# One exponential over both query halves in a two-layer transformer kernel's attention loop

## The chip, the cores and the metric

The program runs on all 8 cores of one Trainium2 chip, each core with a sequence of its own. The metric is the device time in microseconds of the slowest core, one launch for the whole network. Lower is better.

## What is computed

Two pre-layernorm transformer layers with residuals. Layer 0 is attention with rotary embedding and a mixture of 16 experts with a shared one; layer 1 is attention without rotary embedding and a feed-forward block with binarized weights. The change concerns only the attention of both layers:

```python
# x of one core: (2048, 1024); H = 16 heads of Dh = 64
attn = softmax(einsum('bhqd,bhkd->bhqk', q, k) / sqrt(Dh), axis=-1)
out  = einsum('bhqk,bhkd->bhqd', attn, v)
y    = x + out.transpose(0, 2, 1, 3).reshape(B, T, C) @ W_out + b_out
```

## The kernel before

The program is written out by hand as one list of instructions for each engine. `B.emit` appends an instruction to an engine's list and gives back a token (a semaphore and its value), and `B.wait` appends a wait on such a token, unless that engine has already waited for that value or a later one. The order in the lists is the order of the calls, and no scheduler changes it. Each engine takes its list strictly in order, so an instruction behind a wait waits too.

`attention` (L430) projects q, k and v, finds one bound for the scores (`norm_bound`, L609), runs the 16 heads (L503 to L505) and projects the output. Scores are computed transposed: keys on the 128 partitions, queries along the free axis. q has 2048 queries a head, which the code calls two halves `qh` of 1024. Keys are walked in `TC` = 16 chunks `kc` of 128.

`attn_pair` (L654) is one head. For each `kc`:

- `emit_st(qh, kc)` (L662) puts two 128x512 score matmuls (L668) of 64 rows into PSUM columns `qh*1024` to `qh*1024+1023`, so half 0 owns banks 0 and 1 and half 1 owns banks 2 and 3. Ahead of them TensorE waits for `stb_guard[qh]`, the token of the exponential that last read these two banks. Behind them ScalarE gets one exponential of 128x1024 (L676) with a bias column, which waits for this half's scores and writes bf16 into one of four 2 KB tiles `p_t[qh*2 + kc%2]`.
- `emit_pv(qh, kc-1)` (L681) multiplies the chunk before with v: two matmuls (L689) of 128 rows and 65 columns (64 of v and a column of ones, which sums the denominator) into PSUM banks 4 to 7.

```python
for kc in range(TC):
    emit_st(0, kc)
    emit_st(1, kc)
    if kc == 0 and pend is not None:
        self.attn_epilogue(*pend)
    if kc > 0:
        emit_pv(0, kc - 1)
        emit_pv(1, kc - 1)
emit_pv(0, TC - 1)
emit_pv(1, TC - 1)
```

`attn_epilogue` (L709) normalizes the head before and stands in the lists behind the first scores of the next head. For each half, VectorE takes the reciprocal of the denominators (L717) into PSUM banks 2 and 3, ScalarE copies it out (L720), TensorE spreads it over 64 partitions (L725), ScalarE copies that (L731), and VectorE multiplies (L738). The first reciprocal waits for the exponentials of the first scores, because it writes into half 1's score banks.

`norm_bound` also uses `p_t[0]` and `p_t[1]` as scratch, before the heads begin.

Of the kernel before, what the change touches and what calls it, by code (L numbers as in the profile page):

```python
# [9 lines left out]
AF = mybir.ActivationFunctionType  # L10
# [116 lines left out]
def ts(i, n=128):  # L127
    return slice(i * n, (i + 1) * n)


class Prog:
# [106 lines left out]
    def emit_phases(self):  # L238
        b, s = self.b, self
        dram = self.dram  # L240

        A_XLN = 0
        A_K = 32 * 1024
        A_V = 64 * 1024
        A_Q = A_V + TC * (H * (DH + 1)) * 2
        A_CS = A_Q + 32 * 1024
        A_STG = A_CS + 2 * 1024
        assert A_STG + 1024 <= s.arena_bytes, (A_STG, s.arena_bytes)
        s.xln = [s.av(A_XLN + i * 4096, 128, T) for i in range(DC)]
        s.k_fm = [s.av(A_K + i * 4096, 128, T) for i in range(DC)]  # L250
        s.v_tm = [s.av(A_V + i * 2 * H * (DH + 1), 128, H * (DH + 1)) for i in range(TC)]
        s.q_fm = [s.av(A_Q + i * 4096, 128, T) for i in range(DC)]
        s.cs_cos = s.av(A_CS, 128, TC * 32)
        s.cs_sin = s.av(A_CS + TC * 32 * 2, 128, TC * 32)
        s.stage = [s.av(A_STG + i * 512, 128, 256) for i in range(2)]
        s.ohx = s.av(0, 128, T)
        s.outh = [s.ohx] + s.q_fm[:DC - 1]
        s.p_t = [s.av(4 * 1024 + i * 2048, 128, 1024) for i in range(4)]
        s.recip_row = s.av(12 * 1024, 1, 1024)
        s.rbc = s.av(30 * 1024, 128, 1024)  # L260
        s.wout_sb = [s.av(14 * 1024 + i * 2048, 128, 1024) for i in range(DC)]
        s.xbf_st = [s.av(A_K + i * 1024, 128, 512) for i in range(2)]
        s.xsq_st = [s.av(A_K + 2048 + i * 1024, 128, 512) for i in range(2)]
        s.mr_row = s.av(A_K + 4096, 1, 512, F32)

        xt0 = b.emit("sync", lambda e: e.dma_start(
            out=s.x_all[:], in_=dram["xT"]), inc=s.LDX, by=16)
        x_toks = [xt0]
        b.wait("gpsimd", (s.SCONST, b.semval[s.SCONST]))
        ctok = b.emit("gpsimd", lambda e: e.dma_start(  # L270
            out=s.ident[:], in_=dram["ident"]), inc=s.SCONST, by=16)
        b.wait("sync", xt0)
        ctok2 = b.emit("sync", lambda e: e.dma_start(
            out=s.ident_f[:], in_=dram["ident"]), inc=s.LDX, by=16)
        s._idf_tok = ctok2
        b.emit("vector", lambda e: e.memset(s.ones[:], 1.0))
        b.emit("vector", lambda e: e.memset(s.ones_f[:], 1.0))
        b.drain("vector")
        for tok in x_toks:
            b.wait("vector", tok)  # L280
            b.wait("tensor", tok)
        b.wait("tensor", ctok)
        b.wait("vector", ctok)

        self.layernorm()
        if self.upto == "ln0":
            if self.dbg == "xln":
                self.dump(s.xln, 8, 512)
            self.store_x()
            b.replay()  # L290
            return

        self.attention(layer=0)
        if self.upto == "l0a":
            if self.dbg in ("qfm", "kfm", "outh"):
                dsrc = {"qfm": s.q_fm, "kfm": s.k_fm, "outh": s.outh}[self.dbg]
                self.dump(dsrc, 8, 2048)
            self.store_x()
            b.replay()
            return  # L300

        self.layernorm()
        if self.moe():
            return
        if self.upto in ("l0g", "l0r"):
            self.store_x()
            b.replay()
            return
        if self.upto == "l0s":
            self.store_x()  # L310
            b.replay()
            return
        if self.upto == "l0f":
            if self.dbg == "xlntm":
                self.dump(s.xln_tm, 8, 1024)
            elif self.dbg in (s.dbg_moe or {}):
                tl = [t if not callable(getattr(t, "ap", None)) else t[:] for t in s.dbg_moe[self.dbg]]
                self.dump(tl, len(tl), min(2048, tl[0].ap[-1][1]))
            self.store_x()
            b.replay()  # L320
            return

        self.layernorm()
        self.attention(layer=1)
        if self.upto == "l1a":
            self.store_x()
            b.replay()
            return

        self.layernorm()  # L330
        self.l1ffn()
        self.store_x()
        b.replay()
# [320 lines left out]
    def attn_pair(self, h, pend):  # L654
        b, s = self.b, self
        off = (h % 2) * 64
        qt = s.q_fm[h // 2]
        kt = s.k_fm[h // 2]
        ptoks = [None, None]
        etoks = [{}, {}]  # L660

        def emit_st(qh, kc):  # L662
            pss = self.PS[0:128, qh * 1024: qh * 1024 + 1024]
            b.wait("tensor", self.stb_guard.get(qh))
            tokS = None
            for half in range(2):
                tokS = b.emit("tensor", lambda e, pss=pss, kc=kc, half=half,
                              qh=qh: e.matmul(  # L668
                    pss[:, half * 512:(half + 1) * 512],
                    kt[off:off + 64, ts(kc)],  # L670
                    qt[off:off + 64, qh * 1024 + half * 512:qh * 1024 + (half + 1) * 512],
                    start=True, stop=True), inc=(s.TS if half == 1 else None))
            pi = qh * 2 + kc % 2
            b.wait("scalar", tokS)
            b.wait("scalar", self.pt_guard.get(pi))
            etok = b.emit("scalar", lambda e, pss=pss, pi=pi: e.activation(  # L676
                s.p_t[pi][:], pss, AF.Exp, bias=s.mneg_col[:]), inc=s.SS)
            self.stb_guard[qh] = etok
            etoks[qh][kc % 2] = etok

        def emit_pv(qh, kc):  # L681
            pvb = 2048 + qh * 1024
            pi = qh * 2 + kc % 2
            b.wait("tensor", etoks[qh][kc % 2])
            if kc == 0:
                b.wait("tensor", self.pv_guard.get(qh))
            for half in range(2):
                ptoks[qh] = b.emit("tensor", lambda e, kc=kc, half=half, pi=pi,
                              pvb=pvb: e.matmul(  # L689
                    self.PS[0:DH + 1, pvb + half * 512:pvb + (half + 1) * 512],  # L690
                    s.v_tm[kc][:, h * (DH + 1):(h + 1) * (DH + 1)],
                    s.p_t[pi][:, half * 512:(half + 1) * 512],
                    start=(kc == 0), stop=(kc == TC - 1)),
                    inc=(s.TS if half == 1 else None))
            self.pt_guard[pi] = ptoks[qh]

        for kc in range(TC):
            emit_st(0, kc)
            emit_st(1, kc)
            if kc == 0 and pend is not None:  # L700
                self.attn_epilogue(*pend)
            if kc > 0:
# [4 lines that stand above are left out]
        return (h, ptoks[0], ptoks[1])  # L707
# [869 lines left out]
```

How the kernel before makes its waits and increments, by code:

```python
    def emit(self, eng, fn, inc=None, by=1):  # L49
        self.seq[eng] += 1
        if inc is not None:
            self.semval[inc] += by
            val = self.semval[inc]
            sem = self.sems[inc]
            self.plan[eng].append(
                lambda e, fn=fn, sem=sem, by=by: fn(e).then_inc(sem, by))
            return (inc, val)
        self.plan[eng].append(fn)
        return None
# [1 line left out]
    def wait(self, eng, tok):  # L61
        if tok is None:
            return
        name, val = tok
        if self.hw.get((eng, name), 0) >= val:
            return
        self.hw[(eng, name)] = val
        sem = self.sems[name]
        self.seq[eng] += 1
        self.plan[eng].append(lambda e, sem=sem, val=val: e.wait_ge(sem, val))
```

## Time and profile before

| what | value |
|---|---|
| median of 2 runs | 7476.68 us (7466.37 to 7486.99) |
| the profiled execution's own time | 7465.18 us |
| its span on the slowest core (core 0) | 7463.6 us |
| spans of the 8 cores | 7417.6 to 7463.6 us |
| mean granted TensorE clock of the cores | 0.713 to 0.724 |
| TensorE matmul busy | 5213.5 us, 70% of the span |
| ScalarE busy | 2182.5 us, 29% |
| VectorE busy | 1826.7 us, 24% |
| chain that ended last: TensorE / VectorE / DMA / ScalarE | 62% / 13% / 12% / 6% |

The span reaches from the first to the last instruction of the slowest core; the launch's own time is 1.6 us longer. "Busy" of TensorE counts pipelined matmuls whose modelled ends overlap the next one's start, so a run of matmuls reads as 100% busy at either clock. The chain is followed back from the last instruction to whatever released each step, and its shares say what the time went through, averaged over stages with different limits. The granted clock is a share of full speed: 0.50 is 1.2 GHz and 1.00 is 2.4 GHz.

### The profile page before, as it was taken

How to read it: one execution, taken by the hardware profiler on the slowest of the kernel's cores; microseconds unless marked ns; L12 is line 12 of the kernel's file. 1: busy time of each engine (PE TensorE's matmuls, PEld its weight loads, DVE VectorE, ACT ScalarE, POOL GpSimd, SP SyncE). 2: the span in 40 equal slices, each digit the busy share in tenths (PEclk: the TensorE clock that was granted, in tenths of full speed). 3: DMA queues.
4: the chain of work that ended last, by engine and by line, in shares of the span. 5: the costliest groups of instructions: out<-in, count | busy, mean ns of one | idle time of the engine just before them, and what ended most of it. 6: DMA issues, size and time to landing. Idle time of an engine off the chain costs nothing.

```text
span 7463.6 us, 63716 instructions; the slowest of 8 cores (7417.6 to 7463.6 us)
## 1 busy us (share of the span) xinstructions
PE 5213.5 (70%) x23328; PEld 2341.7 (31%) x23468; DVE 1826.7 (24%) x2707; ACT 2182.5 (29%) x3687; POOL 227.5 (3%) x433
## 2 busy tenths in 40 slices
PE   2887777777366656777777777497777777645777
PEld 0542112112142224545455454262211211212323
DVE  4741221122533421121211212523121121420101
ACT  1254444443220001101011010235444444223432
POOL 0000000000000010000000000000000000000000
PEclk6985555556568888887888888595555555668988
DMA  1110000000013347646567473010000000011223
GB/s 46 25 18 6 0 0 0 0 0 0 1 23 57 59 62 128 121 78 121 98 108 132 77 130 74 9 27 12 0 0 0 0 0 0 0 16 27 51 36 97
DMA packets 59580, 306.60 MB, mean 41 GB/s; under 512 B 7536, under 2 KB 7936, under 8 KB 29456
## 3 DMA queue, kind: packets, MB, share of 16 engines
q0 software_dynamic: 57952, 285.67, 21.9%
q1 hardware_dynamic: 1328, 16.84, 0.6%
q8 instruction: 199, 3.26, 0.2%
q14 instruction: 101, 0.83, 0.0%
HBM read 579.65 MB, written 8.39 MB: 79 GB/s over the span
## 4 chain that ended last, share of the span: by engine, by line
PE 62%; DVE 13%; DMA 12%; ACT 6%; issue 5%; DVEq 1%; POOL 0%; ACTq 0%; POOLq 0%; PEldq 0%
PE ps L689 13%; PE ps L668 12%; DVE ps L717 6%; PE ps L540 4%; PE ps L1322 4%; DMA arena<-wu_s 4%; DMA arena<-wd_s 4%; PE ps L1121 3%; PE ps L1254 3%; PE ps L1181 3%; PE ps L1184 2%; PE ps L1385 2%; PE ps L1215 2%; DMA arena<-wsu_s 2%; PE ps L520 1%
## 5 line engine op out<-in xcount | busy, mean ns | idle before, releaser
L676 ACT ACTIVATE arena<-ps,mnegc 128x1024 bf16<-128x1024 f32 x1024 | 1088.8, 1110 | 787.1 <-PE ps L668 787.0
L689 PE MATMUL ps<-arena 128*65 128x512 bf16 x2048 | 968.9, 630 | 0.0
L668 PE MATMUL ps<-arena 64*128 64x512 bf16 x2048 | 954.3, 615 | 13.1 <-ACT arena L731 8.6
L717 DVE RECIPROCAL ps<-ps 1x1024 f32<-1x1024 f32 x64 | 419.8, 6560 | 1848.5 <-ACT arena L676 1739.6
L1181 PE MATMUL ps<-arena 128*128 128x256 bf16 x2048 | 518.1, 297 | 180.9 <-DMA arena<-wu_s 169.7
L1184 PE MATMUL ps<-arena 128*128 128x256 bf16 x2048 | 517.1, 297 | 0.9 <-issue 0.9
L725 PE MATMUL ps<-arena,one 1*64 1x512 bf16 x128 | 65.7, 614 | 628.6 <-ACT arena L720 628.6
L689 PEld LDWEIGHTS ps<-arena 128*65 128x65 bf16 x2048 | 282.9, 162 | 670.2 <-issue 669.9
L1322 PE MATMUL ps<-arena 128*128 128x512 bf16 x1001 | 316.5, 476 | 180.7 <-ACT arena L1311 177.5
L540 PE MATMUL ps<-wbuf,arena 128*128 128x256 bf16 x3072 | 405.0, 275 | 46.8 <-DMA rows<-bqkv 46.5
L668 PEld LDWEIGHTS ps<-arena 64*128 64x128 bf16 x2048 | 208.9, 124 | 712.4 <-issue 708.5
L1215 PE MATMUL ps<-arena 128*128 128x512 bf16 x992 | 289.9, 455 | 192.5 <-DMA arena<-wd_s 171.0
L1192 DVE TENSOR_TENSOR arena<-arena,ps 128x256 bf16<-128x256 bf16 x256 | 107.8, 421 | 927.8 <-ACT arena L1189 927.8
L1121 PE MATMUL ps<-arena 128*128 128x256 bf16 x2048 | 258.6, 295 | 89.8 <-DVE arena L1111 89.8
L540 PEld LDWEIGHTS ps<-wbuf,arena 128*128 128x128 bf16 x3072 | 281.1, 98 | 93.4 <-issue 49.3
L1254 PE MATMUL ps<-arena 128*128 128x512 bf16 x1004 | 247.6, 409 | 64.1 <-DVE arena L1242 49.3
L1181 PEld LDWEIGHTS ps<-arena 128*128 128x128 bf16 x2048 | 217.8, 106 | 232.1 <-issue 191.2
L1189 ACT ACTIVATE arena<-ps 128x256 bf16<-128x256 f32 x256 | 98.1, 383 | 612.6 <-PE ps L1184 612.6
L907 PE MATMUL ps<-arena 128*128 128x512 bf16 x491 | 196.6, 400 | 100.5 <-DMA arena<-wsu_s 99.2
L1121 PEld LDWEIGHTS ps<-arena 128*128 128x128 bf16 x2048 | 215.5, 106 | 136.0 <-issue 96.9
L1385 PE MATMUL ps<-arena 128*128 128x512 bf16 x1002 | 226.1, 383 | 20.4 <-ACT arena L1373 19.2
L352 PE MATMUL ps<-arena,one 128*1 128x512 bf16 x128 | 70.6, 551 | 234.4 <-ACT arena L349 234.2
(175 smaller groups left out, 4858.3 us busy)
## 6 DMA issues: line engine op xcount, KB each, us to landing
arena<-wg_s POOLq DMA_DIRECT2D x64, 1024.0 KB, 10.1
arena<-wu_s POOLq DMA_DIRECT2D x64, 1024.0 KB, 15.2
arena<-wd_s POOLq DMA_DIRECT2D x64, 1024.0 KB, 9.5
arena<-wsd_s POOLq DMA_DIRECT2D x64, 256.0 KB, 3.8
wbuf<-w_s POOLq DMA_DIRECT2D x64, 256.0 KB, 3.7
arena<-w_s POOLq DMA_DIRECT2D x16, 1024.0 KB, 7.8
arena<-wsg_s POOLq DMA_DIRECT2D x8, 1024.0 KB, 9.4
arena<-wsu_s POOLq DMA_DIRECT2D x8, 1024.0 KB, 13.7
```

Source lines behind the costliest of these rows:

```text
L540: b.emit("tensor", lambda e, pst=pst, dc=dc, tc=tc, wb=wb: e.matmul(pst, s.xln[dc][:, ts(tc)], wb[:, dc * 256:(dc + 1) * 256], start=(dc = ...
L668: qh=qh: e.matmul(pss[:, half * 512:(half + 1) * 512], kt[off:off + 64, ts(kc)], qt[off:off + 64, qh * 1024 + half * 512:qh * 1024 + (half ...
L676: etok = b.emit("scalar", lambda e, pss=pss, pi=pi: e.activation(s.p_t[pi][:], pss, AF.Exp, bias=s.mneg_col[:]), inc=s.SS)
L689: pvb=pvb: e.matmul(self.PS[0:DH + 1, pvb + half * 512:pvb + (half + 1) * 512], s.v_tm[kc][:, h * (DH + 1):(h + 1) * (DH + 1)], s.p_t[pi][ ...
L717: trc = b.emit("vector", lambda e, pvb=pvb: e.reciprocal(self.PS[0:1, 1024:2048], self.PS[DH:DH + 1, pvb:pvb + 1024]), inc=s.VS)
L1121: mt = b.emit("tensor", lambda e, psg=psg, tc=tc, dc=dc: e.matmul(psg, s.xln_tm[tc][:, ts(dc)], perm[:, tc * 256:(tc + 1) * 256], start=(t ...
L1181: b.emit("tensor", lambda e, psg=psg, fsq=fsq, dc=dc, wA=wA: e.matmul(psg, wA[:, (fsq * 8 + dc) * 128:(fsq * 8 + dc + 1) * 128], xtok[dc][ ...
L1184: uplast = b.emit("tensor", lambda e, psu=psu, fsq=fsq, dc=dc, wB=wB: e.matmul(psu, wB[:, (fsq * 8 + dc) * 128:(fsq * 8 + dc + 1) * 128], ...
L1215: dlast = b.emit("tensor", lambda e, fs=fs, fsq=fsq, hf=hf, dh=dh, wq=wq: e.matmul(ps_eo[hf][:, dh * 512:(dh + 1) * 512], h_e[fs][:, hf * ...
L1254: mt = b.emit("tensor", lambda e, pss=pss, ei=ei, hf=hf, j=j, dc=dc: e.matmul(pss, eo_sb[ei][hf][:, ts(dc)], pcm[j][:], start=(j == 0), st ...
L1322: mt = b.emit("tensor", lambda e, psh=psh, sdst=sdst, dc=dc, col=col: e.matmul(psh, sdst[:, dc * 128:(dc + 1) * 128], s.xln[dc][:, col], s ...
L1385: mt = b.emit("tensor", lambda e, psd=psd, wbuf2=wbuf2, j=j, hcol=hcol: e.matmul(psd, wbuf2[:, j * 128:(j + 1) * 128], h_t[j][:, hcol], st ...
```

## The change

The two exponentials of one `kc` become one. `emit_st` only gives back its token. A new `emit_exp(kc)` issues a single activation over PSUM columns 0 to 2047 (both halves, four banks) into a 4 KB tile `p_t2[kc%2]`, which lies over two of the old tiles. For that, the four `p_t` tiles are numbered `2*(kc%2) + qh` in place of `qh*2 + kc%2`. The activation waits for the scores of half 1, the later of the two, and for the value matmuls of two chunks ago. Its token becomes `stb_guard` of both halves and the exponential token of both halves.

```diff
--- before.py
+++ after.py
@@ -256,6 +256,7 @@
         s.ohx = s.av(0, 128, T)
         s.outh = [s.ohx] + s.q_fm[:DC - 1]
         s.p_t = [s.av(4 * 1024 + i * 2048, 128, 1024) for i in range(4)]
+        s.p_t2 = [s.av(4 * 1024 + i * 4096, 128, 2048) for i in range(2)]
         s.recip_row = s.av(12 * 1024, 1, 1024)
         s.rbc = s.av(30 * 1024, 128, 1024)
         s.wout_sb = [s.av(14 * 1024 + i * 2048, 128, 1024) for i in range(DC)]
@@ -670,17 +671,21 @@
                     kt[off:off + 64, ts(kc)],
                     qt[off:off + 64, qh * 1024 + half * 512:qh * 1024 + (half + 1) * 512],
                     start=True, stop=True), inc=(s.TS if half == 1 else None))
-            pi = qh * 2 + kc % 2
-            b.wait("scalar", tokS)
-            b.wait("scalar", self.pt_guard.get(pi))
-            etok = b.emit("scalar", lambda e, pss=pss, pi=pi: e.activation(
-                s.p_t[pi][:], pss, AF.Exp, bias=s.mneg_col[:]), inc=s.SS)
-            self.stb_guard[qh] = etok
-            etoks[qh][kc % 2] = etok
+            return tokS
+
+        def emit_exp(kc):
+            pe = kc % 2
+            b.wait("scalar", self.pt_guard.get(2 * pe))
+            b.wait("scalar", self.pt_guard.get(2 * pe + 1))
+            etok = b.emit("scalar", lambda e, pe=pe: e.activation(
+                s.p_t2[pe][:], self.PS[0:128, 0:2048], AF.Exp,
+                bias=s.mneg_col[:]), inc=s.SS)
+            self.stb_guard[0] = self.stb_guard[1] = etok
+            etoks[0][pe] = etoks[1][pe] = etok
 
         def emit_pv(qh, kc):
             pvb = 2048 + qh * 1024
-            pi = qh * 2 + kc % 2
+            pi = 2 * (kc % 2) + qh
             b.wait("tensor", etoks[qh][kc % 2])
             if kc == 0:
                 b.wait("tensor", self.pv_guard.get(qh))
@@ -696,7 +701,9 @@
 
         for kc in range(TC):
             emit_st(0, kc)
-            emit_st(1, kc)
+            tokS = emit_st(1, kc)
+            b.wait("scalar", tokS)
+            emit_exp(kc)
             if kc == 0 and pend is not None:
                 self.attn_epilogue(*pend)
             if kc > 0:
```

In these rows of the program `arena` is the big SBUF buffer, `ps` is PSUM, `mnegc` is the bias column, and SS, TS, VS are the counters that ScalarE, TensorE and VectorE raise. L668 (L669 with the change) is the score matmul, L689 (L694) the value matmul.

TensorE, the last chunk of the first head, up to the first scores of the second head; before:

```order
L689 MATMUL ps<-arena 65x512 x4
L668 MATMUL ps<-arena 128x512 [waits SS]
L668 MATMUL ps<-arena 128x512
L668 MATMUL ps<-arena 128x512 [waits SS]
L668 MATMUL ps<-arena 128x512
L689 MATMUL ps<-arena 65x512 x4
L689 MATMUL ps<-arena 65x512 [waits SS]
L689 MATMUL ps<-arena 65x512
L689 MATMUL ps<-arena 65x512 [waits SS]
L689 MATMUL ps<-arena 65x512
L668 MATMUL ps<-arena 128x512 x4
```

The same place with the change:

```order
L694 MATMUL ps<-arena 65x512 x4
L669 MATMUL ps<-arena 128x512 [waits SS]
L669 MATMUL ps<-arena 128x512 x3
L694 MATMUL ps<-arena 65x512 x4
L694 MATMUL ps<-arena 65x512 [waits SS]
L694 MATMUL ps<-arena 65x512 x3
L669 MATMUL ps<-arena 128x512 x4
```

Each half's scores had a wait of their own on ScalarE, and so had each half's last value matmuls. Now one wait stands ahead of all four score matmuls and one ahead of the last four value matmuls; the order of the matmuls is the same.

ScalarE, from the first exponential through the first epilogue to the second head; before:

```order
L676 ACTIVATE arena<-ps,mnegc 128x1024 [waits JT,JV,TS]
L676 ACTIVATE arena<-ps,mnegc 128x1024 [waits TS] x33
L720 CAST arena<-ps 1x1024 [waits VS]
L731 CAST arena<-ps 64x1024 [waits TS]
L720 CAST arena<-ps 1x1024 [waits VS]
L731 CAST arena<-ps 64x1024 [waits TS]
L676 ACTIVATE arena<-ps,mnegc 128x1024 [waits TS] x32
```

The same place with the change:

```order
L680 ACTIVATE arena<-ps,mnegc 128x2048 [waits JT,JV,TS]
L680 ACTIVATE arena<-ps,mnegc 128x2048 [waits TS] x16
L727 CAST arena<-ps 1x1024 [waits VS]
L738 CAST arena<-ps 64x1024 [waits TS]
L727 CAST arena<-ps 1x1024 [waits VS]
L738 CAST arena<-ps 64x1024 [waits TS]
L680 ACTIVATE arena<-ps,mnegc 128x2048 [waits TS] x16
```

Where 34 passes of 128x1024 stood ahead of the first epilogue there are 17 of 128x2048, and 16 in place of 32 ahead of each later one. L720 and L731 are L727 and L738 now; they stand where they stood.

## Rows read from the trace of the kernel before

**Rows 1.** The page: span, and granted TensorE clock (`PEclk`) in 40 slices.

```profile
span 7463.6 us, 63716 instructions; the slowest of 8 cores (7417.6 to 7463.6 us)
...
PEclk6985555556568888887888888595555555668988
```

**Rows 2.** Windows, two attention loops: length, busy (x) PE, PEld, DVE, ACT, POOL; PEclk, DMA.

```profile
540.00:1951.00 1411.00, 1039.14 (x2432) 286.35 (x2438) 307.78 (x150) 627.93 (x620) 4.25 (x8) 0.54 0.01 2
...
5110.00:6395.00 1285.00, 965.76 (x2121) 252.27 (x2120) 251.45 (x78) 612.46 (x586) 4.24 (x8) 0.52 0.01 2
```

**Rows 3.** The page's costliest groups: exponential, scores, reciprocal; busy us, mean ns, idle before.

```profile
L676 ACT ACTIVATE arena<-ps,mnegc 128x1024 bf16<-128x1024 f32 x1024 | 1088.8, 1110 | 787.1 <-PE ps L668 787.0
...
L668 PE MATMUL ps<-arena 64*128 64x512 bf16 x2048 | 954.3, 615 | 13.1 <-ACT arena L731 8.6
L717 DVE RECIPROCAL ps<-ps 1x1024 f32<-1x1024 f32 x64 | 419.8, 6560 | 1848.5 <-ACT arena L676 1739.6
```

**Rows 4.** Timeline, one steady iteration: start us, length us, engine, line, operation.

```profile
641.54 1.88 PE L668 MATMUL ps<-arena 64*128 64x512 bf16 x4
...
642.67 2.12 ACT L676 ACTIVATE arena<-ps,mnegc 128x1024 bf16<-128x1024 f32 x2 [1.54 <-PE ps L668]
...
643.36 1.91 PE L689 MATMUL ps<-arena 128*65 128x512 bf16 x4
...
645.20 1.88 PE L668 MATMUL ps<-arena 64*128 64x512 bf16 x4
```

**Rows 5.** Timeline, from an epilogue to the first and the last steady score pass of a head.

```profile
626.62 1.00 ACT L731 CAST arena<-ps 64x1024 bf16<-64x1024 f32 x1 [1.54 <-PE ps L725]
...
627.77 1.01 PE L668 MATMUL ps<-arena 64*128 64x512 bf16 x2 [0.56 <-ACT arena L731]
...
628.88 1.11 ACT L676 ACTIVATE arena<-ps,mnegc 128x1024 bf16<-128x1024 f32 x1 [0.24 <-PE ps L668]
...
630.56 1.89 PE L668 MATMUL ps<-arena 64*128 64x512 bf16 x4
...
678.16 1.89 PE L668 MATMUL ps<-arena 64*128 64x512 bf16 x4
```

**Rows 6.** Timeline, end of a head followed by the full clock; and the same point 13 heads on.

```profile
600.42 2.89 PE L689 MATMUL ps<-arena 128*65 128x512 bf16 x8
...
603.24 1.03 PE L668 MATMUL ps<-arena 64*128 64x512 bf16 x4
603.94 2.12 ACT L676 ACTIVATE arena<-ps,mnegc 128x1024 bf16<-128x1024 f32 x2 [2.08 <-PE ps L668]
606.16 6.56 DVE L717 RECIPROCAL ps<-ps 1x1024 f32<-1x1024 f32 x1 [63.42 <-ACT arena L676]
...
1644.33 1.03 PE L668 MATMUL ps<-arena 64*128 64x512 bf16 x4
```

**Rows 7.** Windows, one head’s loop and one end of a head (columns as Rows 2).

```profile
628.00:678.00 50.00, 50.00 (x110) 13.08 (x108) 0.94 (x1) 29.29 (x28) 0.00 (x0) 0.50 0.00 0
600.00:606.00 6.00, 4.28 (x14) 1.45 (x12) 0.00 (x0) 3.92 (x4) 0.00 (x0) 0.78 0.00 0
```

**Rows 8.** Timeline, end of a head that stays at the half clock.

```profile
998.20 1.88 PE L668 MATMUL ps<-arena 64*128 64x512 bf16 x4
...
1000.02 3.62 PE L689 MATMUL ps<-arena 128*65 128x512 bf16 x8
...
1003.57 1.88 PE L668 MATMUL ps<-arena 64*128 64x512 bf16 x4
```

**Rows 9.** Groups of ACT by form: one pass at 512, 1024 and 4096 elements a lane.

```profile
L731 ACT CAST arena<-ps 64x1024 bf16<-64x1024 f32 x64 | 64.3, 1005 | 81.1 <-PE ps L725 81.1
...
L1309 ACT ACTIVATE arena<-wbuf 128x1024 bf16<-128x1024 bf16 x32 | 33.4, 1044 | 20.7 <-DMA wbuf<-w_s 20.7
L1371 ACT ACTIVATE arena<-arena 128x4096 bf16<-128x4096 bf16 x8 | 28.9, 3615 | 0.0
...
L916 ACT ACTIVATE arena<-ps 128x512 bf16<-128x512 f32 x64 | 38.2, 597 | 409.3 <-PE ps L910 409.3
```

## The prediction

> **What bounds the kernel now.** I read the page's clock line first. It stands at 5 in slices 4 to 9 and 28 to 34 [rows 1]; the windows show that these are the two attention loops, 1411 and 1285 us long at a granted clock of 0.54 and 0.52 [rows 2]. The reader is to see that over a third of the span is attention, run at about 1.2 GHz.
>
> Then the costliest groups [rows 3]. Both score matmul (2048) and exponential (1024) belong to these loops, 32 heads of 16 chunks, 512 chunks in all. ScalarE stood idle 787 us ahead of its exponentials, waiting for scores; TensorE hardly waited at all for its own (13.1 us ahead of L668). So TensorE sets the pace inside the loop and ScalarE has room.
>
> The timeline says how much room [rows 4]. A chunk takes 645.20 - 641.54 = 3.66 us (over 13 chunks (678.16 - 630.56) / 13 = 3.66 [rows 5]). In it TensorE issues 4 score matmuls and 4 value matmuls. Their pitch is (3.62 - 1.91) / 4 = 0.43 us, from the run of eight against the run of four [rows 4, 8], so 8 x 0.43 = 3.42 us, and some 0.12 us goes at each switch between the two kinds. ScalarE works 2.12 of the 3.66 us and waits 1.54. The first exponential starts 642.67 - 641.54 = 1.13 us after the first score matmul, once half 0 is done, and runs beside half 1's scores. It ends at 641.54 + 3.25 = 644.79, and TensorE comes back to these banks only at 645.20. That is 0.41 us of slack, and it is all the slack the loop has.
>
> **The change, part by part.** *The exponential itself.* Two passes of 1024 become one of 2048. No row shows this width. The rows give a slope: (3615 - 1044) / 3072 = 0.837 ns an element between 1024 and 4096, and (1005 - 597) / 512 = 0.797 between 512 and 1024 [rows 9]. With 1110 ns at 1024 [rows 3] the pass is 1.93 to 1.97 us; the upper bound, if joining saved nothing, is 2 x 1.11 = 2.22 us. I take 1.96, nearest to the 128-lane rows. ScalarE's work per chunk thus falls by 2.12 - 1.96 = 0.16 us, but its idle time is 1.54, so this buys nothing by itself.
>
> *The start of the exponential.* It now waits for half 1's scores. Two more matmuls at 0.43 us: 1.13 + 0.85 = 1.98 us after the first score matmul instead of 1.13. The other reading agrees: the epilogue's lone pair ran 627.77 to 628.78, and its exponential began at 628.88, 0.10 us behind the end [rows 5]; four matmuls last 1.88 [rows 4], which gives 1.98.
>
> *The next scores.* Half 0's banks are now free only when the whole pass is done, at 1.98 + 1.96 = 3.94. TensorE starts 0.15 us after ScalarE lets it go: L731 ended at 626.62 + 1.00 = 627.62 and L668 followed at 627.77 [rows 5]. So the next score matmul stands at 4.09 us. The cover for this wait is the value matmuls of the chunk before, and they are issued by 3.54 and end in the switch at 3.66. The cover is gone 0.43 us too early. The loop turns from TensorE's 3.66 us into a closed ring, scores, exponential, scores, of 4.09 us. Behind the waiting score matmuls everything else on TensorE waits, this chunk's value products too; the epilogue stands outside the steady ring.
>
> *A whole head.* The same pass is on the path once in each chunk, but not everywhere at the same price:
> - first scores to first reciprocal: now 1.13 + 2.12 + 0.10 = 3.35 (the 0.10 from 603.94 + 2.12 to 606.16 [rows 6]); then 1.98 + 1.96 + 0.10 = 4.04; +0.69
> - after the epilogue, from the lone pair to the next scores: now 630.56 - 627.77 = 2.79 [rows 5]; then 1.11 + 1.96 + 0.15 = 3.22; +0.43
> - 13 steady chunks: 13 x 0.43 = +5.56
> - last chunk: the last four value matmuls used to follow the four before them without a break (eight in 3.62 us, next head's scores 1003.57 - 998.20 = 5.37 after the last ones [rows 8]). Now they wait for the joined exponential until 4.09, and the next head starts at 4.09 + 1.71 + 0.13 = 5.93; +0.56
>
> That is +7.24 us a head. The reciprocals, copies and products of the epilogue (6.56 us of VectorE twice a head [rows 3]) keep their order and length.
>
> *The clock at the ends of heads.* Within the loop the clock is 0.50 throughout [rows 7]. At the end of some heads it rises: behind 600.42 eight value matmuls took 2.89 us instead of 3.62 and the four scores behind them 1.03 instead of 1.88 [rows 6, 8], with 0.78 granted over those 6 us [rows 7]. Of the 14 heads that begin from 603.24 to 1644.33, these two and six between open with scores of 1.03 us. Such a head saves 3.55 - 2.82 = 0.73 us in the eight and 3.35 - 2.92 = 0.43 up to the reciprocal, 1.16 at most; over all heads, half of them warm and some of them late, I estimate 0.36. The only unbroken run of eight 128-row matmuls in a head stands right before the rise, and the change cuts it by 4.09 - 3.54 = 0.55 us. I count these 0.36 us as lost (bounds 0 and 0.58, half of 1.16).
>
> *The sum.* 32 x (7.24 + 0.36) = 243 us. In the two first heads the load of ScalarE's table also slips behind the second pair; that is below 2 us and left out. The profiled execution took 7465.2 us, so with the change 7708 us. That execution lies 11.5 us under the median of the runs shown, and against the median the step would be 3.1%; a measurement of this kernel can tell some 2% (150 us) from no change.
>
> The Trainium skill weighs in once with a price. Its page "ScalarE: Activation LUTs", section "What ACT_TABLE_LOAD costs", gives a pass of 2048 with a bias column as about 1990 ns. By that the sum would be 512 x 0.03 = 15 us more, 7723 us; no run here has that width yet, and the sum above goes by the rows.
>
> **The rivals.**
>
> *Full clock in the loop (faster).* The clock could come up inside the loop and stay up. Then the ring is shorter: four scores last 1.03 [rows 6], so 1.03 + 0.10 + 1.96 + 0.15 = 3.24 us a chunk against 3.66, -5.5 us in 13 chunks, -0.16 to the reciprocal, and the end of the head 3.24 + 4 x 0.22 + 0.1 = 4.2 against 5.37, -1.16. With the 0.36 that some heads already have, -6.5 us a head, -207 us, 7258 us. It decides when more than about 54% of the heads' chunks run warm (243 against 207), and to show as faster by 2% it takes about 85%. For it: the clock does rise after an unbroken run. Against: the loop of before has matmuls on TensorE for all of 50 us in a 50 us window and is granted 0.50 [rows 7], and the change only opens longer holes. The Trainium skill's page "TensorE: Matmul & The Clock Gate", section "Why this matters for your kernels", says that continuously busy matmuls reach the full clock and that only long idle gaps lose it. By that rule the loop of before should run warm, and the loop of after too, since its hole of 0.55 us is short. The trace disagrees already: 0.50 with holes of 0.12 us.
>
> *ScalarE's work decides (within 2%).* If the shorter ScalarE work were what the loop waits for, the gain would be 512 x 0.16 = 82 us, 7383 us. For it: 787 us of idle time stand beside the exponentials and the fixed cost of 512 passes goes. Against: that idle time is ScalarE waiting for TensorE, not the other way round, and L668 waited 13.1 us in all.
>
> *The joined pass saves nothing (slower still).* At 2.22 us the pass adds 0.26 us in each of 16 chunks: 512 x 0.26 = 133 us more, 7841 us. For it: the input spans four PSUM banks, twice what any row shows, and the first pass of a pair used to overlap the second. Against: 4096 elements from SBUF cost less than four times 1044.
>
> *The joined pass is hidden.* For the change to do no harm the pass would have to end by 3.66 - 0.15, that is last 1.53 us; the lowest bound is 1.93. I give this no chance of its own.
>
> **How the numbers follow.** Forecast 0.85; pass at 2.22 us 0.05; ScalarE's work decides 0.06; full clock 0.04. The likeliest case has its own range: pass at 1.93, -15 us; the head-end clock kept, -11; waits between the engines 0.05 shorter, -25: down to 7657. Upwards, a pass of 2.05 adds 46 and lost clock at its bound 7, so 7761. The range 7640 to 7790 adds something to both for the parts of the program that the change does not touch and for the way to 7841. Slower by over 2%: 0.85 + 0.05 = 0.90; within 2%: 0.06; faster by over 2%: 0.04.
>
> **What would show it.** In the profile of the changed kernel: one group of 128x2048 x512 at about 1.96 us; TensorE's idle time ahead of the score matmuls grown from 13 us to some 0.36 us a chunk (4.09 less 1.82 + 1.91, the modelled end of the value matmuls), around 180 us, released by ScalarE; score passes 4.09 us apart; in each chunk an exponential that starts 1.98 us after its first score matmul; the last eight value matmuls of a head in two groups of four; a clock of 0.50 through the attention loops with fewer rises; and everything outside them as before. If score passes are under 3.66 us apart with the clock at 1.00, the forecast falls to the first rival; if TensorE shows no wait, to the second.

## The result, and the profile after

| what | value |
|---|---|
| the changed kernel, median of 11 runs | 7860.65 us (7707.62 to 7903.14) |
| the kernel before, beside it, median of 10 | 7501.61 us (7460.01 to 7645.18) |
| ratio to the kernel before | 1.0322, 95% interval 1.0286 to 1.0358 |
| the profiled execution | 7777.36 us, span 7775.8 us on core 7 |

The medians mix executions in which one die ran at a lower clock with others, so the ratio, which leaves those out, is the result: 3.2% slower. The fastest of the 11 is 7707.62 us.

The page of the changed kernel: span, granted clock in 40 slices, the shares of the chain that ended last, and the groups that answer to [rows 3].

```profile
span 7775.8 us, 62350 instructions; the slowest of 8 cores (7671.3 to 7775.8 us)
...
PEclk6975555555658888888888887775555555676777
...
PE 50%; ACT 18%; DVE 13%; DMA 11%; issue 6%; DVEq 1%; ACTq 0%; POOL 0%; POOLq 0%; PEldq 0%
...
L680 ACT ACTIVATE arena<-ps,mnegc 128x2048 bf16<-128x2048 f32 x512 | 1007.1, 1967 | 1087.8 <-PE ps L669 1087.8
L669 PE MATMUL ps<-arena 64*128 64x512 bf16 x2048 | 945.6, 610 | 180.0 <-ACT arena L680 170.8
L694 PE MATMUL ps<-arena 128*65 128x512 bf16 x2048 | 977.4, 631 | 11.6 <-ACT arena L680 11.6
```

ScalarE appears as expected: 512 passes of 1967 ns, 1007.1 us busy where 1088.8 stood, 82 us less work. Its idle time ahead of them grew from 787 to 1087.8 us. The line to look at is L669's: TensorE waits 180.0 us ahead of its scores, 170.8 of it for ScalarE, where L668 waited 13.1. L694 hardly waits, 11.6 us, all of it at the ends of heads. In the chain L680 now has the largest share, 13%, ahead of the scores with 12%.

The timeline of one steady chunk of the changed kernel (start us, length us, engine, line, operation, idle time before and what ended it), which answers to [rows 4]:

```profile
640.46 1.86 PE L669 MATMUL ps<-arena 64*128 64x512 bf16 x4 [0.36 <-ACT arena L680]
...
642.25 1.92 PE L694 MATMUL ps<-arena 128*65 128x512 bf16 x4
642.42 1.97 ACT L680 ACTIVATE arena<-ps,mnegc 128x2048 bf16<-128x2048 f32 x1 [2.10 <-PE ps L669]
...
644.53 1.86 PE L669 MATMUL ps<-arena 64*128 64x512 bf16 x4 [0.36 <-ACT arena L680]
```

The reader is to see the closed ring. The pass starts 642.42 - 640.46 = 1.96 us after the first score matmul, ends at 644.39, and the next scores come 0.14 us behind it, at 644.53. That is 4.07 us against 3.66. TensorE's value matmuls are done at 642.25 + 1.92 = 644.17, and the 0.36 us of idle time in the last row is the hole.

The end of a head, which answers to [rows 6, 8]:

```profile
693.37 1.86 PE L669 MATMUL ps<-arena 64*128 64x512 bf16 x4 [0.36 <-ACT arena L680]
...
695.16 1.92 PE L694 MATMUL ps<-arena 128*65 128x512 bf16 x4
695.33 1.97 ACT L680 ACTIVATE arena<-ps,mnegc 128x2048 bf16<-128x2048 f32 x1 [2.10 <-PE ps L669]
...
697.44 1.44 PE L694 MATMUL ps<-arena 128*65 128x512 bf16 x4 [0.36 <-ACT arena L680]
...
698.81 1.03 PE L669 MATMUL ps<-arena 64*128 64x512 bf16 x4
```

The eight value matmuls have become four and four, with 0.36 us between, and yet the second four take 1.44 us and the scores behind them 1.03: the clock still rises here.

To see where the time came from, core 0 is read in both kernels (an `x2` or `x3` in a row of scores is the edge of the window that was asked for), from the first score matmul to the last reciprocal of each attention loop. Before:

```profile
543.50 1.01 PE L668 MATMUL ps<-arena 64*128 64x512 bf16 x2 [0.43 <-ACTq L85]
...
1815.40 6.56 DVE L717 RECIPROCAL ps<-ps 1x1024 f32<-1x1024 f32 x1
...
5119.97 1.44 PE L668 MATMUL ps<-arena 64*128 64x512 bf16 x3 [0.43 <-ACTq L85]
...
6392.00 6.56 DVE L717 RECIPROCAL ps<-ps 1x1024 f32<-1x1024 f32 x1
```

After:

```profile
542.56 1.86 PE L669 MATMUL ps<-arena 64*128 64x512 bf16 x4 [0.43 <-ACTq L85]
...
1927.41 6.56 DVE L724 RECIPROCAL ps<-ps 1x1024 f32<-1x1024 f32 x1
...
5242.81 1.43 PE L669 MATMUL ps<-arena 64*128 64x512 bf16 x3 [0.43 <-ACTq L85]
...
6625.28 6.56 DVE L724 RECIPROCAL ps<-ps 1x1024 f32<-1x1024 f32 x1
```

Layer 0 took 1271.90 us and takes 1384.85; layer 1 took 1272.03 and takes 1382.47. That is 112.95 + 110.44 = 223.4 us of the 232.9 us by which core 0's span grew; what lies between the loops grew by 10.8 us and the rest did not grow. The slowest core of this execution was another one:

```profile
core 0: 7696.5 us, clock 0.708
...
core 7: 7775.8 us, clock 0.693
```

Core 7's last reciprocal starts at 6638.3 us, so what follows takes 7775.8 - 6638.3 = 1137.5 us, against 7696.5 - 6625.3 = 1071.2 on core 0. These 66 us lie behind both loops, at a granted clock of 0.74 against 0.82 on core 0, in code that the change does not touch; no run here was made to explain them.

### The profile page after: what moved, and what is told of

It is laid out like the page before. It is cut to its first block, busy times and chain, and to the rows that moved or that the text cites. A ratio compares the mean times of both kernels' runs of the same rounds, so it can differ in the third digit from the quotient of the medians.

```text
span 7775.8 us, 62350 instructions; the slowest of 8 cores (7671.3 to 7775.8 us)
## 1 busy us (share of the span) xinstructions
PE 5350.9 (69%) x23468; PEld 2360.3 (30%) x23468; DVE 1826.3 (23%) x2707; ACT 2101.3 (27%) x3175; POOL 227.6 (3%) x433
## 3 DMA queue, kind: packets, MB, share of 16 engines
q8 instruction: 197, 3.23, 0.2%
## 4 chain that ended last, share of the span: by engine, by line
PE 50%; ACT 18%; DVE 13%; DMA 11%; issue 6%; DVEq 1%; ACTq 0%; POOL 0%; POOLq 0%; PEldq 0%
ACT arena L680 13%; PE ps L669 12%; DVE ps L724 5%; PE ps L541 4%; PE ps L1329 4%; DMA arena<-wu_s 4%; DMA arena<-wd_s 4%; PE ps L1392 4%; PE ps L1128 3%; PE ps L1261 3%; PE ps L1188 2%; PE ps L1191 2%; PE ps L1222 2%; PE ps L521 1%; DMA arena<-wsu_s 1%
## 5 line engine op out<-in xcount | busy, mean ns | idle before, releaser
L680 ACT ACTIVATE arena<-ps,mnegc 128x2048 bf16<-128x2048 f32 x512 | 1007.1, 1967 | 1087.8 <-PE ps L669 1087.8
L669 PE MATMUL ps<-arena 64*128 64x512 bf16 x2048 | 945.6, 610 | 180.0 <-ACT arena L680 170.8
L694 PE MATMUL ps<-arena 128*65 128x512 bf16 x2048 | 977.4, 631 | 11.6 <-ACT arena L680 11.6
L1188 PE MATMUL ps<-arena 128*128 128x256 bf16 x2048 | 509.9, 294 | 183.5 <-DMA arena<-wu_s 171.1
L1191 PE MATMUL ps<-arena 128*128 128x256 bf16 x2048 | 508.8, 294 | 0.0
L694 PEld LDWEIGHTS ps<-arena 128*65 128x65 bf16 x2048 | 278.3, 161 | 693.5 <-issue 693.5
L669 PEld LDWEIGHTS ps<-arena 64*128 64x128 bf16 x2048 | 210.5, 121 | 899.1 <-issue 895.7
L1329 PE MATMUL ps<-arena 128*128 128x512 bf16 x1024 | 336.6, 495 | 176.7 <-ACT arena L1318 176.7
L541 PE MATMUL ps<-wbuf,arena 128*128 128x256 bf16 x3072 | 424.6, 284 | 48.0 <-DMA rows<-bqkv 47.7
L1222 PE MATMUL ps<-arena 128*128 128x512 bf16 x1024 | 297.0, 455 | 186.8 <-DMA arena<-wd_s 175.1
L1128 PE MATMUL ps<-arena 128*128 128x256 bf16 x2048 | 256.7, 293 | 89.7 <-DVE arena L1118 89.7
L1261 PE MATMUL ps<-arena 128*128 128x512 bf16 x1024 | 254.9, 416 | 62.8 <-DVE arena L1249 49.3
L1392 PE MATMUL ps<-arena 128*128 128x512 bf16 x1024 | 274.5, 441 | 14.6 <-ACT arena L1380 14.6
L914 PE MATMUL ps<-arena 128*128 128x512 bf16 x512 | 204.9, 400 | 108.0 <-DMA arena<-wsu_s 106.7
## 6 DMA issues: line engine op xcount, KB each, us to landing
arena<-wu_s POOLq DMA_DIRECT2D x64, 1024.0 KB, 15.2
```

The lines of the kernel that those rows point to most:

```text
L541: b.emit("tensor", lambda e, pst=pst, dc=dc, tc=tc, wb=wb: e.matmul(pst, s.xln[dc][:, ts(tc)], wb[:, dc * 256:(dc + 1) * 256], start=(dc = ...
L669: qh=qh: e.matmul(pss[:, half * 512:(half + 1) * 512], kt[off:off + 64, ts(kc)], qt[off:off + 64, qh * 1024 + half * 512:qh * 1024 + (half ...
L680: etok = b.emit("scalar", lambda e, pe=pe: e.activation(s.p_t2[pe][:], self.PS[0:128, 0:2048], AF.Exp, bias=s.mneg_col[:]), inc=s.SS)
L694: pvb=pvb: e.matmul(self.PS[0:DH + 1, pvb + half * 512:pvb + (half + 1) * 512], s.v_tm[kc][:, h * (DH + 1):(h + 1) * (DH + 1)], s.p_t[pi][ ...
L1128: mt = b.emit("tensor", lambda e, psg=psg, tc=tc, dc=dc: e.matmul(psg, s.xln_tm[tc][:, ts(dc)], perm[:, tc * 256:(tc + 1) * 256], start=(t ...
L1188: b.emit("tensor", lambda e, psg=psg, fsq=fsq, dc=dc, wA=wA: e.matmul(psg, wA[:, (fsq * 8 + dc) * 128:(fsq * 8 + dc + 1) * 128], xtok[dc][ ...
```

## The experiments

Theory A was the prediction's: it takes both halves of the change, the late start and the late release of the banks, to close scores and exponential into a ring longer than TensorE's own work. B and C say that one half alone does it, D that the wide pass does. F and G, further down, are about the clock. The edits are shown shortened, with comments added; `...` stands for what is left out, and `wbuf` is an SBUF tile that the attention loop does not use otherwise.

### Late start alone

```diff
 emit_st(0, kc)
-emit_st(1, kc)              # each issued its own exponential
+tokS = emit_st(1, kc)
+b.wait("scalar", tokS)
+emit_exp(0, kc)             # 128x1024, frees half 0's banks
+emit_exp(1, kc)             # 128x1024, frees half 1's banks
```

> The kernel before, with its two exponentials of 128x1024 for each chunk, but both wait for the scores of half 1; each half's banks are still released by its own exponential. Theory A (closed ring: only the late start and the late release together cost): inside the loop exponential 0 ends at 1.98 + 1.11 = 3.09 us and exponential 1 at 4.10 us after the chunk's first score matmul, half 0's next scores stand at 3.66 and half 1's at 4.52, so nothing waits and score passes stay 3.66 us apart. Only the first reciprocal of each epilogue comes 0.85 us later: 32 x 0.85 = 27 us, ratio about 1.004. Theory B (the late start alone is the cost): score passes about 4.1 us apart, ratio about 1.03.

Its fastest run took 7488.5 us, that of the kernel before on the same chip 7471.2 us, 0.2% apart; there is no ratio with an interval for this run. The timeline:

```profile
650.44 1.88 PE L668 MATMUL ps<-arena 64*128 64x512 bf16 x4
...
652.42 2.12 ACT L679 ACTIVATE arena<-ps,mnegc 128x1024 bf16<-128x1024 f32 x2 [1.27 <-PE ps L668]
...
654.11 1.46 PE L668 MATMUL ps<-arena 64*128 64x512 bf16 x3
```

The exponentials start 652.42 - 650.44 = 1.98 us after the first score matmul, as late as in the changed kernel (1.96), and scores still stand 654.11 - 650.44 = 3.67 us apart. The start came 0.85 us later and nothing waited, so the loop of before had more room than the prediction's 0.41 us. At the end of the head the reciprocal is late:

```profile
604.07 1.62 PE L668 MATMUL ps<-arena 64*128 64x512 bf16 x4
...
608.01 6.56 DVE L723 RECIPROCAL ps<-ps 1x1024 f32<-1x1024 f32 x1 [66.03 <-ACT arena L679]
```

608.01 - 604.07 = 3.94 us, against 3.35 for a head at the half clock before; expected were 4.2 there, and this head's clock rose inside its scores. Over the 30 heads of core 0 that follow another, the way from the first to the second score pass grew by 15.7 us, where 27 were expected. Theory B falls.

### Late release alone

```diff
-self.stb_guard[qh] = etok
+if qh == 1:
+    self.stb_guard[0] = self.stb_guard[1] = etok
```

> The kernel before, with its two exponentials each waiting for its own half, but the next scores of both halves wait for the second exponential. Theory A: that exponential ends 3.25 us after the chunk's first score matmul, TensorE could go on at 3.40 and has value matmuls until 3.66, so nothing moves: 3.66 us a chunk, ratio 1.000. Theory C (the late release alone is the cost): TensorE's idle time ahead of the scores rises from 13 us to well over 100 us and the ratio is about 1.03.

Measured: ratio 1.0021 (0.9998 to 1.0043). The score group of the page:

```profile
L668 PE MATMUL ps<-arena 64*128 64x512 bf16 x2048 | 954.4, 615 | 15.2 <-ACT arena L732 8.6
```

15.2 us of idle time instead of 13.1. Theory C falls.

### Both, with two passes

The two edits above together; the wide pass is absent.

> Late start and late release together, but with two passes of 128x1024 in place of the joined one. Theory A: ring of 1.98 + 2.12 + 0.15 = 4.25 us a chunk, +0.59 in 13 chunks, +0.85 to the first reciprocal, +0.59 behind the lone pair, the last eight value matmuls unbroken: some +9.1 us a head, 292 us in all, ratio about 1.039, slower than the changed kernel by its longer ScalarE work (0.16 us in each chunk). Theory D (the wide pass over four PSUM banks is itself what costs): without the wide pass the ratio stays near 1.00.

Measured: ratio 1.0373 (1.0329 to 1.0418), fastest run 7754.8 us.

```profile
646.18 1.86 PE L668 MATMUL ps<-arena 64*128 64x512 bf16 x4 [0.51 <-ACT arena L679]
...
648.14 2.12 ACT L679 ACTIVATE arena<-ps,mnegc 128x1024 bf16<-128x1024 f32 x2 [2.10 <-PE ps L668]
...
650.40 1.86 PE L668 MATMUL ps<-arena 64*128 64x512 bf16 x4 [0.51 <-ACT arena L679]
```

The chunk is 650.40 - 646.18 = 4.22 us, for 4.25 expected, with the hole on the same row. The slowdown is here without any wide pass, so D falls. Whether it is larger than the changed kernel's the ratios can't tell, as their intervals overlap; the rows can. Joining the passes is worth something once the ring is closed: 4.22 - 4.07 = 0.15 us a chunk, which is the 0.15 us by which 2.12 exceeds 1.97.

### The joined pass made short

```diff
-s.p_t2[pe][:], self.PS[0:128, 0:2048], AF.Exp,
+s.p_t2[pe][:, 0:1408], self.PS[0:128, 0:1408], AF.Exp,
```

This kernel leaves out the exponentials of the last 640 columns of each chunk.

> The changed kernel with a joined exponential over the first 1408 of the 2048 columns; the exponentials of the last 640 query columns of each chunk are left out. The pass should last 1.967 - 640 x 0.000836 = 1.43 us, so the ring is 1.96 + 1.43 + 0.14 = 3.53 us and falls under TensorE's own 3.66. Theory A: score passes 3.66 us apart again with the same waits and the same instruction count as the changed kernel; first reciprocal 1.98 + 1.43 + 0.10 = 3.51 against 3.35 before, ratio about 1.00 (0.998 to 1.003). Theory D: still clearly above 1.01.

Measured: ratio 1.0010 (0.9993 to 1.0026).

```profile
646.86 1.88 PE L669 MATMUL ps<-arena 64*128 64x512 bf16 x4
...
648.84 1.44 ACT L680 ACTIVATE arena<-ps,mnegc 128x1408 bf16<-128x1408 f32 x1 [2.22 <-PE ps L669]
...
650.52 1.89 PE L669 MATMUL ps<-arena 64*128 64x512 bf16 x4
```

The pass lasts 1.44 us, ends at 650.28, and the scores at 650.52 do not wait for it: 3.66 us a chunk, with every wait of the changed kernel in place. So the waits by themselves cost nothing; what costs is the part of the pass that reaches beyond TensorE's other work.

### 128-row scores: the rival of the full clock

This run changes what TensorE does in the loop and leaves the waits alone.

```diff
+# per head, on VectorE, beside the loop before it:
+tensor_copy(wbuf[h % 2][off:off + 64, :], k_fm[h // 2][off:off + 64, :])
-kt[off:off + 64, ts(kc)], qt[off:off + 64, ...]
+wbuf[h % 2][:, ts(kc)],   qt[:, ...]     # the other 64 rows of wbuf are zero
```

> The kernel before with score matmuls of 128 rows in place of 64: the keys of a head are copied into a tile whose other 64 rows are zero, and the queries of both heads of a pair stream past it, so the scores are unchanged. The copies are VectorE's and lie beside the loop. This tests the rival of a full clock in the loop, with the two exponentials as before. Theory F (in the runs so far the rise came only behind unbroken 128-row matmuls, so 128-row scores let the loop run at the full clock): chunks fall from 3.66 us to ScalarE's own 2.1 us or so (two passes back to back), the loops lose some 13 x 1.5 us a head, 600 us in all, ratio about 0.92. Theory G (the loop stays at 0.50 with any scores): 3.66 us a chunk, ratio 1.00.

Measured: ratio 0.9087 (0.9023 to 0.9151), fastest run 6780 us. Steady chunks, and a window over them (columns as in [rows 2]):

```profile
621.18 0.59 PE L681 MATMUL ps<-arena,wbuf 128*128 128x512 bf16 x2
...
622.12 0.59 PE L681 MATMUL ps<-arena,wbuf 128*128 128x512 bf16 x2 [0.35 <-ACT arena L689]
...
622.55 1.02 PE L703 MATMUL ps<-arena 128*65 128x512 bf16 x4
...
625.43 0.59 PE L681 MATMUL ps<-arena,wbuf 128*128 128x512 bf16 x2
```

```profile
616.00:640.00 24.00, 21.21 (x92) 8.47 (x91) 0.00 (x0) 23.41 (x24) 0.00 (x0) 1.00 0.00 0
```

The clock is 1.00, four value matmuls take 1.02 us instead of 1.91, two chunks take 625.43 - 621.18 = 4.25 us, and ScalarE is busy for 23.41 of 24 us: the pace is now its own, 2.12 us a chunk. These rows are from core 6. Not every head kept 1.00: the 32 heads of core 0 in the same execution were granted 0.79 to 1.00 over their steady chunks, which took 2.12 to 2.37 us. None was near 0.50 or 3.66 us, so theory F holds for this loop in that 128-row scores bring the clock up. Its reason, a rise only behind unbroken 128-row matmuls, did not fit even the changed kernel, whose clock rose behind two groups of four with a gap.

The control, with the same copies but matmuls over the 64 rows of the head:

```diff
-wbuf[h % 2][:, ts(kc)],   qt[:, ...]
+wbuf[h % 2][off:off + 64, ts(kc)], qt[off:off + 64, ...]
```

> A control for the 128-row run: the same copies of the keys into the same tile by VectorE, but the score matmuls take only the 64 rows of the head, as in the kernel before; two exponentials. If the 128 rows themselves brought the full clock, this run is as the kernel before: granted clock 0.50 in the loop, 3.66 us a chunk, some 7475 us. If the copy or the tile did it, it runs at the full clock with about 2.1 us a chunk and some 6800 us.

Measured: ratio 1.0035 (0.9977 to 1.0092).

```profile
645.46 1.88 PE L681 MATMUL ps<-arena,wbuf 64*128 64x512 bf16 x4
...
649.12 1.88 PE L681 MATMUL ps<-arena,wbuf 64*128 64x512 bf16 x4
```

```profile
650.00:680.00 30.00, 30.00 (x67) 7.80 (x65) 0.00 (x0) 17.42 (x17) 0.00 (x0) 0.50 0.00 0
```

3.66 us a chunk and 0.50 again. The copies cost nothing that can be told, and the rows of the score matmuls are what the clock followed. No run shows why.

### The change at the full clock

The changed kernel with the 128-row scores of the run above.

> The changed kernel with the same 128-row scores. At the half clock it is as the changed kernel, 4.07 us a chunk, ratio 1.03. At the full clock the ring of the joined pass is 1.03 + 0.10 + 1.97 + 0.14 = 3.24 us against 2.1 us for two passes, so the change would cost more there: some 13 x 1.1 us a head, about 460 us more than the run with two passes at full clock, ratio about 0.98 to the kernel before. If the holes of the ring (TensorE busy 1.9 of 3.2 us) bring the clock down again, it falls back to 4.07 us and a ratio of 1.03.

Measured: ratio 0.9841 (0.9771 to 0.9911) to the kernel before, against 0.9087 without the joined pass.

```profile
640.39 1.02 PE L682 MATMUL ps<-arena,wbuf 128*128 128x512 bf16 x4 [1.35 <-ACT arena L694]
...
641.51 1.97 ACT L694 ACTIVATE arena<-ps,mnegc 128x2048 bf16<-128x2048 f32 x1 [1.26 <-PE ps L682]
...
643.62 1.02 PE L682 MATMUL ps<-arena,wbuf 128*128 128x512 bf16 x4 [1.35 <-ACT arena L694]
```

```profile
640.00:660.00 20.00, 11.53 (x49) 4.70 (x50) 0.00 (x0) 12.05 (x7) 0.00 (x0) 1.00 0.00 0
```

The clock is 1.00 although TensorE is busy for only 11.53 of 20 us, so the holes of the ring do not bring it down. The ring is 643.62 - 640.39 = 3.23 us (3.24 expected), with 1.35 us of idle time on TensorE in each chunk. The same change that costs 0.41 us a chunk at the half clock costs 1.1 us here, 8% of the kernel (0.9841 / 0.9087 = 1.083; the fastest runs, 7335 and 6780 us, give the same).

### The stop between heads

The timelines of before show a second thing [rows 5, 6]: between a head's first and second score pass lie some 23 us, in which VectorE takes two reciprocals of 6.56 us out of PSUM and everything waits.

```diff
+# when a head ends: copy out of PSUM, then reciprocals beside the next head
+tensor_copy(o[qh][0:65, :], PS[0:65, pvb:pvb + 1024])    # frees banks 4 to 7
+reciprocal(rcp[qh], o[qh][64:65, :])                     # to a bf16 row
-attn_epilogue(*pend)                                     # at kc == 0
+# behind chunk 8 (half 0) and chunk 11 (half 1) of the next head:
+matmul(PS[0:64, 1024:2048], ones[0:1, 0:64], rcp[qh])
+tensor_tensor(out, PS[0:64, 1024:2048], o[qh][0:64, :], mult)
```

> The kernel before with two exponentials and 64-row scores, but another epilogue: VectorE first copies the finished sums out of PSUM into SBUF (about 1.2 us a half, beside the next head's first scores), takes the reciprocals from there beside the loop, and the spreading matmuls and the final product stand behind chunks 8 and 11 of the next head. The 22.9 to 23.4 us between a head's first and second score pass should become about 3.7, and each of the two insertions should cost some 1.6 us. 30 of 32 heads: 30 x (19.5 - 3.2) = 490 us less, ratio about 0.935. If the clock or the loop were what the time hangs on and not this stop, the ratio stays near 1.

Measured: ratio 0.9244 (0.9218 to 0.9271).

```profile
602.19 2.35 DVE L723 COPY wbuf<-ps 65x1024 f32<-65x1024 f32 x2 [60.56 <-PE ps L692]
...
602.66 1.03 PE L671 MATMUL ps<-arena 64*128 64x512 bf16 x4
...
604.62 0.59 PE L671 MATMUL ps<-arena 64*128 64x512 bf16 x2 [0.92 <-ACT arena L679]
604.64 12.95 DVE L731 RECIPROCAL arena<-wbuf 1x1024 bf16<-1x1024 f32 x2
```

Scores at 602.66 are followed by scores at 604.62, 1.96 us later (3.7 expected), with both reciprocals (12.95 us) beside them. An insertion:

```profile
646.54 1.06 PE L740 MATMUL ps<-arena,one 1*64 1x512 bf16 x2
...
647.53 1.03 PE L671 MATMUL ps<-arena 64*128 64x512 bf16 x2
...
649.06 1.01 PE L671 MATMUL ps<-arena 64*128 64x512 bf16 x2 [0.51 <-DVE arena L748]
```

The spreading pair takes 647.53 - 646.54 = 0.99 us, and the wait for VectorE's product pulls the four score matmuls apart by 0.51 us of idle time. The 13 steady chunks of a head, with the two insertions among them, took 3.3 us more than before, so an insertion costs 1.65 us (1.6 expected).

### Both together, and the change on top of it

The 128-row scores and the new epilogue in one kernel. The copied sums lie in `wbuf`, where the 128-row run kept its keys, so only the odd head's keys of a pair are copied, and its rows in the original tile are then zeroed for the even head.

> 128-row scores and the new epilogue together, two exponentials a chunk. By theory F the loop runs at ScalarE's 2.1 us a chunk without the stop between heads: 7465 less 770 for 512 chunks and less about 480 for the epilogues, some 6200 us, ratio about 0.83. By theory G it equals the run with the new epilogue alone, about 0.935.

Measured: ratio 0.8309 (0.8273 to 0.8344), fastest run 6210 us. It beats both kernels. Its exponentials:

```profile
L693 ACT ACTIVATE arena<-ps,mnegc 128x1024 bf16<-128x1024 f32 x1024 | 1074.3, 1112 | 221.3 <-PE ps L685 205.9
```

The same with `emit_exp(kc)` over both halves, as in the change:

> The fastest kernel so far (128-row scores, new epilogue, two exponentials) with the joined exponential. Theory A: at the full clock the joined pass closes a ring of 3.23 us where two passes run back to back at 2.12, so it loses about 1.1 us a chunk; from the runs with and without it at 128 rows (7335 against 6780 us at their fastest) some 550 us more: about 6760 us, ratio 0.905 to the kernel before, against 0.831 without the joined pass. If the longer ScalarE work of two passes were what bounds the fastest kernel and the ring could be hidden once the stop between heads is gone, it would instead be 80 us faster, 6130 us.

Measured: ratio 0.9101 (0.9021 to 0.9181), fastest run 6793 us. Its exponentials, and a window from the last chunks of one head into the next, with TensorE busy 23.28 of 40 us:

```profile
L698 ACT ACTIVATE arena<-ps,mnegc 128x2048 bf16<-128x2048 f32 x512 | 1007.4, 1968 | 807.3 <-PE ps L686 807.3
...
650.00:690.00 40.00, 23.28 (x92) 8.94 (x92) 15.92 (x6) 23.16 (x12) 0.00 (x0) 0.96 0.00 1
```

Once more the joined pass costs over 500 us (6793 against 6210 us). It saves 1074.3 - 1007.4 = 67 us of ScalarE work, and ScalarE's idle time ahead of the exponentials grows from 221.3 to 807.3 us.

## Why the prediction was right

The forecast was 7708 us in a range of 7640 to 7790; the ratio of 1.0322 on the forecast's own base of 7465.2 us is 7706 us. The mechanism is the one that was forecast. That the total came within 2 us of the forecast is luck: the interval alone is 27 us to either side, and errors of opposite sign, given below, cancel in it. Point by point:

- **What bounds the loop.** TensorE's 3.66 us: right. "0.41 us of slack, and it is all the slack the loop has": wrong. The row read for it holds both passes of a chunk [rows 4], but the banks to which TensorE comes back at 645.20 are half 0's, and they are free when the first pass ends, at 1.13 + 1.11 = 2.24 us. With the handoff of 0.15 half 0's next scores could start at 2.39 and start at 3.66: 1.27 us of room; half 1's, 0.86 us behind half 0's, could start at 3.40 and start at 4.52: 1.12 us. That is why the late start alone, 0.85 us, fitted. The 0.41 us (0.26 with the handoff) is the room that is left when the release is late, and it took the late release too to make the late start cost. The ring of the changed kernel was reckoned from its own start and end, so this error touched no number of the sum. The short joined pass ran at 3.66.
- **The pass.** 1.96 us taken, 1967 ns measured. The estimate from the slopes of [rows 9] was good, and four banks cost nothing extra; the rival at 2.22 us is out. The Trainium skill's 1990 ns ("ScalarE: Activation LUTs", section "What ACT_TABLE_LOAD costs") is 1.2% above the 1967 ns measured.
- **The start.** 1.98 taken, 1.96 measured; the release 0.15 taken, 0.14 measured. The ring is 4.07 us for 4.09 forecast, which over 13 chunks of 32 heads is 8 us too much.
- **The clock at the ends of heads.** This step failed. The prediction counted the 0.36 us a head, 11.5 us in all, as lost, since the unbroken run of eight is cut. The clock rose all the same: of the 15 heads of core 0's first layer that follow another (610.78 to 1829.36 us) 7 open with scores of 1.03 us, where 8 of 14 had, and the head shown above does so behind two groups of four. Over both layers it is 15 of 30 heads, where 16 had. Summed on core 0 against heads at the half clock, the rises had given 11.6 us, as the prediction estimated, and give 13.5 us with the change: a head that opens at the full clock is 24.07 - 23.22 = 0.85 us sooner at its second score pass, where it was 23.37 - 22.94 = 0.43 us before, since the joined pass waits for all four score matmuls. A rise behind the eight was read as needing the eight unbroken, which [rows 6, 8] did not show.
- **The sum.** 243 us forecast for the loops, 223.4 measured on core 0; 20 us of difference are mostly these two terms. What lies between the loops took 10.8 us more on that core, which no step forecast and no run explains; it brings the total back towards the forecast.
- **The full-clock rival.** It was given 0.04, and the changed kernel's clock line stands at 5 in the loops, so it did not come. The run with 128-row scores and the joined pass shows what it would have been worth: the heads of core 0 took 178 us less than before, for 207 in the price. The price left out that a head's third score pass follows the second after 4.53 us there, as in the changed kernel, and after 4.10 before (14 us in all). And it compared a full-clock ring of 3.24 us with a half-clock loop of 3.66. At the full clock the kernel without the change does 2.12 us a chunk, and the ring's 3.23 is the worse by far. The Trainium skill's rule ("TensorE: Matmul & The Clock Gate", section "Why this matters for your kernels") that continuous work reaches the full clock and long idle gaps lose it did not describe the 64-row loop. It fits the 128-row one with the joined pass, which kept 1.00 in the window shown over repeated gaps of 1.35 us.
- **ScalarE's work decides.** Out at the half clock: 82 us less ScalarE work came with 233 us more span on core 0. In the 128-row loop ScalarE does decide, and even there the joined pass loses.

## What to carry to other kernels

Before merging two instructions that each hand a buffer back, draw the ring: producer, consumer, hand-back. Merging delays the start to the last input and the release to the last output at once; here it was free only while the whole ring stayed shorter than the other work of the engine that sets the pace (a ring of 1.98 + 1.44 + 0.14 = 3.56 us cost nothing, one of 4.07 cost 3.2%). And an engine that reads as busy throughout can still be the thing to change, when it is busy at half its clock.

## What had not been expected of the hardware

- The granted clock followed the rows of the score matmuls: 0.50 with 64 rows (TensorE busy 30 of 30 us), 1.00 with 128 (busy 21.21 of 24 us, and even 11.53 of 20 us), with heads down to 0.79 in between. These are the same scores in the same number of matmuls, 3.66 against 2.12 us a chunk.
- The clock rose behind a group of four, a gap of 0.36 us and another four, about as often as it had behind eight unbroken ones (15 against 16 of 30 heads on core 0).
- A VectorE reciprocal over one lane costs 6.5 us for 1024 elements from SBUF to bf16 (12.95 us for two) as from PSUM to f32 (6.56 us each); the epilogue that moves it beside the loop was worth 7.6%, making it cheaper was not tried.
